# Order of SP's loads, ring of chunks and place of the bias sum in a fused attention, expert and attention kernel

## The chip, the cores and the metric

One core of a Trainium2 chip runs one program. Its engines are TensorE (PE), VectorE (DVE), ScalarE (ACT) and GpSimd (POOL); SyncE (SP) issues nearly all plain DMAs, POOL the indirect ones. The metric is the device time of one execution in microseconds.

## What is computed

x is 16 batches of 256 rows of 256 numbers, all float32. Four residual steps follow each other:

```
x = x + xattn0(layernorm(x), ctx)            # 16 heads of 16, context of 120 rows
x = x + ffn0(layernorm(x))                   # 0.5*gelu(x@shared_W+shared_b) + the two best of
                                             # 8 experts (256 -> 1024 -> 256), then layernorm*gamma+beta
x = x + xattn1(layernorm(x), ctx, ctx, mask) # one head of 256, masked softmax
x = x + ffn1(layernorm(x))                   # blocks of 32 rounded to a 6-bit grid, times
                                             # the weight rounded alike, plus a bias of 256
```

## The kernel before

The order of each engine's work is written out by hand; engines meet at semaphores only. Each queue is in order: whatever stands behind a wait on SP or POOL waits with it.

**Attention stage** (`attention_phase`). Cycles b = -2 to 15, one batch each, as two tiles of 128 rows, t = 2b and 2b+1. In cycle b PE, DVE, ACT and POOL work on batch b, prepare batch b+1 (transposes, keys, queries) and finish tiles t-3 to t-1: `residual(t)` on POOL (L782) adds the rows of x that `load_residual` (L639) fetched to a_xres; `stats2` on DVE (L1094) needs it, `add_beta` (L785) follows on POOL, `store_x2` (L646) on SP waits for that. SP also loads x and context, one sixteenth of the expert weights w1 and w2 per cycle (`load_expert_weights`, 512 KB each), and stores normalised rows (`store_xn2`) and the shared product (`store_shared`). From cycle 9 on POOL writes rows of 8 bytes into the experts' buckets (`routing.put`, L420), 128 a time.

**Hand-over.** In the last cycles and behind them calls through `starts` begin the expert stage: `slots` (L1401) on SP reads a register per expert tile and loads the rows' numbers to b_slots, part 0 for tiles 0 to 3, part 1 for 4 to 8; `gather` (L1479) on POOL fetches a tile's rows by them; `tile_weights` (L1638) on DVE copies an expert's w1 to b_w and waits, for tile 0, for all of w1 (L1641); `load_chunk` fetches shared rows for a gelu.

**Expert stage** (`expert_phase`). 71 tiles of 128 rows. Chunks of the shared product (16 of two tiles) go through a ring of CHUNK_RING buffers: load, gelu on ACT, store to ffn_rows. Results b_y (KEPT_Y buffers) are added to ffn_rows by an indirect DMA from tile 9 on. Four quarters of the routing are done in it, too.

**Last stage** (`second_phase`). Cycles c = -3 to 18, a batch each. `attended` (L2092) on DVE makes x4; its normalised form is rounded in blocks (`scales` on DVE, `to_blocks` on POOL, `round_blocks` on ACT, `scale_back` on POOL), transposed and multiplied by the weight on PE into c_f_ps. Ahead of that product ACT lays the bias into c_f_ps (`lay_bias`, L2215) and PE adds x4 to it (`start_result`, L2260).

## Time and profile before

| | |
|---|---|
| time, 3 runs | 1000.6, 1001.94, 1003.58 us (median 1001.94) |
| profiled execution | 1001.94 us, span 1000.2 us |
| mean granted TensorE clock | 0.986 of 2.4 GHz |
| busy: PE, DVE, ACT, POOL | 936.7, 530.0, 518.0, 494.5 us |
| HBM read, written | 56.74, 31.39 MB |
| PE in the experts: first and second product, 71 tiles | 266.2 us (L1562), 263.1 us (L1583) |

Attention takes the first 290 us, the experts go to about 840, the last stage takes the rest. Busy time of PE is modelled from the issue of its instructions, so that a full PE may still have room; the idle time that a row names ahead of an instruction, and what ended it, says more. A row of the timeline merges instructions of a kind in a row: start, duration, count, and in brackets the idle time of that engine before them.

### The profile page before, as it was taken

The page shows a single profiled execution, that of the slowest core. Times are in us where ns is not written, and L with a number is a line of the kernel's source. Part 1 is how long each engine was busy: PE and PEld are TensorE (multiplying, and loading weights), DVE is VectorE, ACT ScalarE, POOL GpSimd, SP SyncE. Part 2 cuts the span into 40 slices and gives each one's busy share as a digit, 9 for nine tenths or more (in the row PEclk, how much of TensorE's full clock was granted, in tenths as well). Part 3 has the DMA queues.
Part 4 walks back from the last instruction along what each step waited for, and adds up shares of the span by engine and source line. Part 5 has one row for each costly group of instructions (what it writes and reads, how often), then busy time and mean ns, then how long its engine had stood idle before and what let it go on. Part 6 is the DMA issues. An engine that isn't in the chain of part 4 may idle for free. (4 is left out here: it accounts for less than half of the span.)

```text
span 1000.2 us, 22041 instructions
## 1 busy us (share of the span) xinstructions
PE 936.7 (94%) x7133; PEld 799.8 (80%) x7133; DVE 530.0 (53%) x1300; ACT 518.0 (52%) x1310; POOL 494.5 (49%) x659
## 2 busy tenths in 40 slices
PE   5999999999979978989999999999999999899775
PEld 4777777776758967979999999999999998677553
DVE  2788898889863432442323232232323233799972
ACT  3777877777654623323333334333333334587774
POOL 2444344665653073755554444344444432477763
PEclk8999999999999998989999999999999999999999
DMA  6345564655443452443332222212122216523301
GB/s 203 109 138 164 152 192 133 154 159 142 128 117 107 158 103 54 30 41 50 59 54 43 38 44 29 36 33 43 32 44 32 42 30 172 156 76 112 99 33 43
DMA packets 90735, 89.58 MB, mean 90 GB/s; under 512 B 19808, under 2 KB 85792, under 8 KB 90496
## 3 DMA queue, kind: packets, MB, share of 16 engines
q1 hardware_dynamic: 74944, 69.48, 23.7%
q0 software_dynamic: 15680, 18.69, 12.9%
q8 instruction: 62, 1.02, 0.5%
q14 instruction: 49, 0.40, 0.2%
HBM read 56.74 MB, written 31.39 MB: 88 GB/s over the span
## 5 line engine op out<-in xcount | busy, mean ns | idle before, releaser
L1732 ACT ACTIVATE b_hiddenT<-b_H,b_b 128x128 f32<-128x128 f32 x568 | 161.9, 368 | 337.3 <-PE b_H L1562 302.0
L1562 PEld LDWEIGHTS b_H<-b_rowsT,b_w 128*128 128x128 f32 x2272 | 265.3, 192 | 9.0 <-issue 5.3
L1562 PE MATMUL b_H<-b_rowsT,b_w 128*128 128x128 f32 x2272 | 266.2, 275 | 4.5 <-issue 4.5
L1583 PE MATMUL b_Y<-w_sb,b_hiddenT 128*128 x1136 | 263.1, 385 | 3.5 <-issue 3.3
L1583 PEld LDWEIGHTS b_Y<-w_sb,b_hiddenT 128*128 128x128 f32 x1136 | 213.6, 193 | 34.3 <-issue 7.6
L1500 POOL DMA_INDIRECT ffn_rows<-b_y,b_slots x71 | 139.4, 1963 | 192.3 <-DVE b_y L1667 122.8
L1663 DVE TENSOR_TENSOR b_y<-b_Y,b_b 128x256 f32<-128x256 f32 x71 | 30.1, 425 | 318.2 <-PE b_Y L1583 274.3
L1650 DVE COPY b_w<-w_sb 128x2048 f32 x71 | 87.5, 1233 | 36.9 <-issue 31.4
L1489 POOL DMA_INDIRECT b_rows<-xn_rows,b_slots x71 | 75.2, 1059 | 60.5 <-PE b_xT L1551 42.0
L1235 ACT COPY a_probsT<-a_T 120x512 f32<-120x512 f32 x128 | 74.8, 585 | 52.0 <-PE a_T L935 44.5
L420 POOL DMA_INDIRECT buckets<-r_pay,r_place x64 | 68.9, 1076 | 55.6 <-DVE r_place L410 34.4
L935 PE MATMUL a_T<-ident,a_probs 128*120 128x128 f32 x512 | 78.6, 282 | 1.7 <-ACT a_probs L1227 1.5
L1068 DVE TENSOR_REDUCE a_max<-a_S 128x8 f32<-128x960 f32 x64 | 73.5, 1149 | 8.6 <-PE a_S L915 8.3
L1076 DVE TENSOR_TENSOR a_probs<-a_S,a_max 128x960 f32<-128x960 f32 x64 | 73.2, 1144 | 0.9 <-issue 0.2
L935 PEld LDWEIGHTS a_T<-ident,a_probs 128*120 128x120 f32 x512 | 58.5, 140 | 13.9 <-issue 9.3
L1227 ACT ACTIVATE a_probs<-a_probs 128x960 f32<-128x960 f32 x64 | 64.4, 1007 | 7.5 <-DVE a_probs L1076 5.2
L782 POOL TENSOR_TENSOR a_x<-a_x,a_xres 128x256 f32<-128x256 f32 x32 | 24.4, 763 | 85.7 <-DVE a_x L1089 80.4
L949 PE MATMUL a_O<-a_probsT,a_vaug 120*32 120x128 f32 x1024 | 54.3, 285 | 0.4 <-ACT a_probsT L1235 0.3
L949 PEld LDWEIGHTS a_O<-a_probsT,a_vaug 120*32 120x32 f32 x1024 | 20.2, 108 | 29.0 <-issue 23.6
L915 PE MATMUL a_S<-a_kbd,a_qT 32*128 32x240 f32 x512 | 35.7, 394 | 0.8 <-ACT a_qT L1211 0.8
L984 PE MATMUL a_M<-a_wsg,a_xn2T 128*128 128x264 f32 x128 | 35.6, 401 | 0.2 <-ACT a_xn2T L1250 0.2
L2135 ACT ACTIVATE c_xn<-c_x,c_x_nb,c_x_rstd 128x256 f32<-128x256 f32 x64 | 34.8, 593 | 0.7 <-POOL c_x_nb L1976 0.7
(229 smaller groups left out, 1280.4 us busy)
## 6 DMA issues: line engine op xcount, KB each, us to landing
w_sb<-in_L_ffn_W SPq DMA_DIRECT2D x32, 512.0 KB
a_xin<-in_x SPq DMA_DIRECT2D x16, 256.0 KB
...
```

The costliest lines, as they stand in the source:

```text
L420: pool.indirect_dma_start(bucket_d, IndirectOffsetOnAxis(place[:, t, k:k + 1], 0), pay[:, t, k, :], None).then_inc(s_put[g // 2], 16)
L935: i = pe.transpose(T_ps[q % 2][0:CTX, j * P:(j + 1) * P], pr[q // 2][:, 4 * (q % 2) + j, :], ident[:])
L949: i = pe.matmul(O_ps[VB * j:VB * (j + 1), q * P:(q + 1) * P], vaug[t // 2 % 2][0:CTX, 4 * q + j, :], pT[q % 2][0:CTX, j, :], start=True, s ...
L1068: dve.tensor_reduce(mx[h][:].rearrange("p (r j) -> p r j", r=RG), scores_of(h), AX.X, ALU.max).then_inc(s_mx, 1)
L1076: dve.tensor_tensor(pr[h][:].rearrange("p (r j) c -> p r j c", r=RG), scores_of(h), mx[h][:].rearrange("p (r j) -> p r j", r=RG).unsqueeze ...
L1235: act.copy(pT[q % 2][0:CTX].rearrange("p j n -> p (j n)"), T_ps[q % 2][0:CTX, :]).then_inc(s_T, 1)
L1489: pool.indirect_dma_start(xg[n % AHEAD][:], None, xn2_d, IndirectOffsetOnAxis(iw[:].bitcast(I32)[:, n, 0:1], 0)).then_inc(s_x[n % AHEAD], 16)
L1500: pool.indirect_dma_start(acc_d, IndirectOffsetOnAxis(iw[:].bitcast(I32)[:, n, 0:1], 0), y[n % KEPT_Y][:], None, bounds_check=TOK + SPARE - 1,
L1562: j = pe.matmul(H_ps[i][:, c * P:(c + 1) * P], w1c[i][:, k * HID + c * P:k * HID + (c + 1) * P], xT[:, k * P:(k + 1) * P], start=(k == 0), ...
L1583: j = pe.matmul(y_ps[i][:, 0:D], hT[i][:, c * P:(c + 1) * P], w2_sb[:, bass.ds(e * (HB * D) + c * D, D)], start=(c == 0), stop=(c == HB - 1))
L1650: dve.tensor_copy(w1c[i][:], w1_sb[:, bass.ds(e * (KC * HID), KC * HID)])
L1732: j = act.activation(hT[i][:, c * P:(c + 1) * P], H_ps[i][:, c * P:(c + 1) * P], ACT.Gelu, bias=b1c[i][:, c:c + 1])
```

## The change

On SP: a cycle loads its expert weights for b and not b+2, the residual rows one tile later (t-1 and t for t and t+1), stores and chunk loads come ahead of `slots` and `load_b2`, and the residual rows of the last tile follow behind the loop. The ring has five chunks for six, each load of a chunk comes one place later, and the scale buffers that lay in the sixth have their own space. On POOL `gather(0)` moves ahead of three bucket puts; on DVE the weights of tile 1 are copied behind `stats2` of the last tile. Twelve y buffers for eleven. In the last stage POOL sums x4 and the bias (`add_bias`), PE starts the product with that sum, and ACT's copy of the bias and PE's first filling of c_f_ps go.

```diff
@@ -39,7 +39,7 @@
 EARLY_TILES = 24
 GROUPS = 4
 SPARE = P
-CHUNK_RING = 6
+CHUNK_RING = 5
 CHUNKS = 16
 CHUNK = TILES // CHUNKS * D
 EPS = 1e-5
@@ -688,34 +688,33 @@
                 sp.dma_start(wsg[:, :, D:SG], gate_w.rearrange("(k p) n -> p k n", p=P)
                              ).then_inc(s_wsg, 16)
 
-
-
             for b in CYCLES:
                 t = 2 * b
                 load_x(b + 2)
-                load_residual(t)
+                load_residual(t - 1)
                 store_x2(t - 2)
                 load_ctx(b + 2)
                 if b == CYCLES[0]:
                     load_weights()
-                load_residual(t + 1)
-                load_expert_weights(b + 2)
+                load_expert_weights(b)
+                load_residual(t)
+                store_shared(t - 3)
+                store_xn2(t - 1)
+                store_x2(t - 1)
+                store_xn2(t - 2)
+                store_shared(t - 2)
+                if 4 <= b < 7:
+                    routing.fill_buckets(sp, b - 4)
+                if b == 1:
+                    sp.dma_start(b1_rows[:], b1.rearrange("e (c p) -> (e c) p", p=P)).then_inc(s_b12, 16)
+                for c in {B - 4: (0, 1), B - 3: (2, 3), B - 2: (4,)}.get(b, ()):
+                    starts["load_chunk"](sp, c)
                 if b == B - 2:
                     starts["slots"](sp, 0)
                 if b == B - 1:
                     starts["load_b2"](sp)
                     starts["slots"](sp, 1)
-                store_shared(t - 3)
-                store_xn2(t - 1)
-                store_x2(t - 1)
-                store_xn2(t - 2)
-                store_shared(t - 2)
-                if b == 1:
-                    sp.dma_start(b1_rows[:], b1.rearrange("e (c p) -> (e c) p", p=P)).then_inc(s_b12, 16)
-                if 4 <= b < 7:
-                    routing.fill_buckets(sp, b - 4)
-                for c in {B - 5: (0, 1), B - 4: (2, 3), B - 3: (4, 5)}.get(b, ()):
-                    starts["load_chunk"](sp, c)
+            load_residual(TILES - 1)
             store_shared(TILES - 3)
             store_x2(TILES - 2)
             store_xn2(TILES - 2)
@@ -816,6 +815,8 @@
                 add_beta(t - 3)
                 inverse_std2(t - 2)
 
+                if b == B - 1:
+                    starts["gather"](pool, 0)
                 put_some(b, 3)
                 if 1 <= b < 5:
                     routing.constants(pool, b - 1)
@@ -824,8 +825,6 @@
                 inverse_std2(t - 1)
                 key_blocks(b + 1)
                 inverse_std1(b + 2)
-                if b == B - 1:
-                    starts["gather"](pool, 0)
                 put_some(b, 1 if b < FIRST_PUT + 4 else 3 if b == B - 1 else 2)
             assert placed[0] == 4 * GT
             residual(TILES - 2)
@@ -1167,9 +1166,9 @@
             t = TILES - 1
             keep_shared(t - 2)
             normalise2(t - 1)
-            starts["weights"](dve, 1)
             over_sums(t)
             stats2(t)
+            starts["weights"](dve, 1)
             keep_shared(t - 1)
             normalise2(t)
             routing.table(dve, 1, 3)
@@ -1330,7 +1329,7 @@
         NS = SLOT_TILES
         AHEAD = 4
         FIRST_ADD = CHUNKS // 2 + 1
-        KEPT_Y = FIRST_ADD + 2
+        KEPT_Y = FIRST_ADD + 3
         iw, xg, xT, b1T, b1c = (early[k] for k in ("iw", "xg", "xT", "b1T", "b1c"))
 
         PARTS = ((0, 4), (4, FIRST_TILES), (FIRST_TILES, 14), (14, 19), (19, EARLY_TILES),
@@ -1348,8 +1347,9 @@
                                 .rearrange("p (k d) -> p k d", k=KC) for i in range(5))
 
         vq, mg = wq, wk
-        am, sc, rsc = (spare[:, (CHUNK_RING - 1) * CHUNK + i * 2 * NB:
-                             (CHUNK_RING - 1) * CHUNK + (i + 1) * 2 * NB] for i in range(3))
+        am = sb("b_amax", [P, 2 * NB])
+        sc = sb("b_scale", [P, 2 * NB])
+        rsc = sb("b_rscale", [P, 2 * NB])
         H_ps = [ps(f"b_H{i}", [P, HID]) for i in range(2)]
         y_ps = [ps(f"b_Y{i}", [P, 2 * D]) for i in range(2)]
         x_ps = ps("b_xT", [P, 2 * D])
@@ -1806,7 +1806,7 @@
         nmax, psum_, rs = (ring("c_nmax", [P, 2], n=2), ring("c_prob_sum", [P, 2], n=2),
                            ring("c_rs", [P, 2], n=2))
         pT = ring("c_probsT", [P, 2, P], n=2)
-        x4, xn4 = ring("c_x4_", T2, n=2), ring("c_xn4_", T2, n=2)
+        x4, xn4, x4b = ring("c_x4_", T2, n=2), ring("c_xn4_", T2, n=2), ring("c_x4b", T2, n=2)
         am, sc, rsc = (ring("c_amax", [P, 2 * NB], n=2), ring("c_scale", [P, 2 * NB], n=2),
                        ring("c_rscale", [P, 2 * NB], n=2))
         vq, q8 = ring("c_vq", T2, n=2), ring("c_q8_", T2, FP8, n=2)
@@ -1976,6 +1976,15 @@
                     pool.tensor_tensor(g.nb[i][:], g.nm[i][:], g.rstd[i][:], ALU.mult
                                        ).then_inc(g.s_r, 1)
 
+            def add_bias(n):
+                if not exists(n):
+                    return
+                pool.wait_ge(s_x4, n + 1)
+                ge(pool, s_f_p, n - 1)
+                pool.tensor_tensor(x4b[n % 2][:], x4[n % 2][:],
+                                   fb[:].unsqueeze(1).broadcast_to(T2), ALU.add
+                                   ).then_inc(s_x4b, 1)
+
             def to_blocks(n):
                 if not exists(n):
                     return
@@ -2001,6 +2010,7 @@
                 scale_back(c - 2)
                 inverse_std(N4, c - 1, s_xn4)
                 inverse_std(N3, c + 1, s_xn3)
+                add_bias(c - 1)
                 to_blocks(c - 1)
                 inverse_std(NA, c + 3, s_x3)
 
@@ -2097,7 +2107,7 @@
                 dve.reciprocal(rs[i][:], psum_[i][:]).then_inc(s_rs, 1)
                 dve.wait_ge(s_rs, n + 1)
                 dve.wait_ge(s_o_p, n + 1)
-                ge(dve, s_f_p, n - 1)
+                ge(dve, s_x4b, n - 1)
                 ge(dve, s_xn4, n - 1)
                 for u in range(2):
                     j = dve.scalar_tensor_tensor(out=x4[i][:, u, :], in0=o_ps[:, u, :],
@@ -2211,15 +2221,6 @@
                 act.wait_ge(s_f_p, n + 1)
                 ge(act, s_ost[n % 2], 16 * (n // 2))
                 act.copy(o[n % 2][:], f_ps[:]).then_inc(s_o, 1)
-
-            def lay_bias(n):
-                if not exists(n):
-                    return
-                if n == 0:
-                    act.wait_ge(second["s_vec"], 32)
-                    act.wait_ge(s_fb, 1)
-                ge(act, s_o, n)
-                act.copy(f_ps[:], fb[:].unsqueeze(1).broadcast_to(T2)).then_inc(s_fb, 1)
 
             load_exp_and_log(nc, act)
             keep_context(0)
@@ -2236,7 +2237,6 @@
                 keep_probsT(c)
                 normalise_x3(c + 1)
                 keep_result(c - 2)
-                lay_bias(c - 1)
                 if late(n + 3) and n + 3 > EARLY:
                     keep_context(n + 3)
                 round_blocks(c - 1)
@@ -2260,12 +2260,11 @@
             def start_result(n):
                 if not exists(n):
                     return
-
-                pe.wait_ge(s_x4, n + 1)
-                pe.wait_ge(s_fb, n + 2)
+                pe.wait_ge(s_x4b, n + 1)
+                ge(pe, s_o, n)
                 pe.matmul(f_ps[:].rearrange("p u d -> p (u d)"), ident[:],
-                          x4[n % 2][:].rearrange("p u d -> p (u d)"),
-                          start=False, stop=False, skip_group_check=True)
+                          x4b[n % 2][:].rearrange("p u d -> p (u d)"),
+                          start=True, stop=False, skip_group_check=True)
 
             def linear(n):
                 if not exists(n):
@@ -2354,10 +2353,6 @@
                 values(n)
             for s, value in past["experts"]:
                 pe.wait_ge(s, value)
-
-            pe.matmul(f_ps[:].rearrange("p u d -> p (u d)"), ident[:],
-                      wdT[:].rearrange("p k d -> p (k d)"), start=True, stop=True,
-                      skip_group_check=True).then_inc(s_fb, 1)
             for c in CYCLES:
                 n = c + EARLY
                 turn_probs(c)
```

SP from the end of cycle 13 to the row numbers in cycle 14; first before (b_spare are the chunks, a_xres the residual rows, b_slots the row numbers of tiles 0 to 3):

```order
L659 DMA xn_rows<-a_xn_1 128x256
L650 DMA x_rows<-a_x_1 128x256
L659 DMA xn_rows<-a_xn_0 128x256
L666 DMA shared_rows<-a_shared 128x256
L1436 DMA b_spare<-shared_rows 128x2x256 x2
L643 DMA a_xres<-in_x 128x256
L650 DMA x_rows<-a_x_0 128x256
L643 DMA a_xres<-in_x 128x256
L1408 TENSOR_LOAD r_tile_row
L1408 ISA x2
L1409 ISA
L1409 DMA b_slots<-buckets 128x2
```

And now:

```order
L643 DMA a_xres<-in_x 128x256
L666 DMA shared_rows<-a_shared 128x256
L659 DMA xn_rows<-a_xn_1 128x256
L650 DMA x_rows<-a_x_1 128x256
L659 DMA xn_rows<-a_xn_0 128x256
L666 DMA shared_rows<-a_shared 128x256
L1436 DMA b_spare<-shared_rows 128x2x256
L1408 TENSOR_LOAD r_tile_row
L1408 ISA x2
L1409 ISA
L1409 DMA b_slots<-buckets 128x2
```

Before, the row numbers follow a residual load, ahead of the five stores of the cycle (not shown); now they follow these stores and a chunk load.

POOL at the start of cycle 15, around the residual of tile 29 (the second row of L782); first before:

```order
L782 TENSOR_TENSOR a_x_0<-a_x_0,a_xres 128x256
L791 TENSOR_TENSOR a_x_1<-a_x_1,a_beta 128x256
L772 TENSOR_SCALAR a_var_eps<-a_mv 128x1
L775 TENSOR_TENSOR a_rstd<-a_var_eps,a_minus_half 128x1
L420 DMA buckets<-r_pay,r_place 32896x2 x3
L782 TENSOR_TENSOR a_x_1<-a_x_1,a_xres 128x256
L791 TENSOR_TENSOR a_x_0<-a_x_0,a_beta 128x256
L772 TENSOR_SCALAR a_var_eps<-a_mv 128x1
L775 TENSOR_TENSOR a_rstd<-a_var_eps,a_minus_half 128x1
L1489 DMA b_rows<-xn_rows,b_slots 128x256
L420 DMA buckets<-r_pay,r_place 32896x2 x3
L782 TENSOR_TENSOR a_x_0<-a_x_0,a_xres 128x256
```

And now, where b_rows is the gather of tile 0's rows:

```order
L799 TENSOR_TENSOR a_kbd<-a_kT,a_head_mask 128x240 x2
L420 DMA buckets<-r_pay,r_place 32896x2 x2
L781 TENSOR_TENSOR a_x_0<-a_x_0,a_xres 128x256
L790 TENSOR_TENSOR a_x_1<-a_x_1,a_beta 128x256
L771 TENSOR_SCALAR a_var_eps<-a_mv 128x1
L774 TENSOR_TENSOR a_rstd<-a_var_eps,a_minus_half 128x1
L1489 DMA b_rows<-xn_rows,b_slots 128x256
L420 DMA buckets<-r_pay,r_place 32896x2 x3
L781 TENSOR_TENSOR a_x_1<-a_x_1,a_xres 128x256
```

The gather (L1489) stood behind residual(29) and now stands ahead of it and of three puts.

DVE behind attention's last cycle, where L1650 copies the weights of expert tile 1; first before:

```order
L1108 TENSOR_SCALAR a_xn_0<-a_x_0,a_mv,a_rstd 128x256
L1572 TENSOR_LOAD r_tile_expert
L1572 ISA x2
L1650 ISA
L1650 COPY b_w_1<-w_sb 128x2048
L1651 ISA
L1651 COPY b_b_1<-b_b1T 128x8
L1086 RECIPROCAL a_rinv<-a_M 128x16
L1089 TENSOR_TENSOR a_x_1<-a_M,a_rinv 128x256
L1098 BN_STATS a_bn<-a_x_1 128x6
L1100 BN_AGGR a_mv<-a_bn 128x2
```

And now:

```order
L1107 TENSOR_SCALAR a_xn_0<-a_x_0,a_mv,a_rstd 128x256
L1085 RECIPROCAL a_rinv<-a_M 128x16
L1088 TENSOR_TENSOR a_x_1<-a_M,a_rinv 128x256
L1097 BN_STATS a_bn<-a_x_1 128x6
L1099 BN_AGGR a_mv<-a_bn 128x2
L1572 TENSOR_LOAD r_tile_expert
L1572 ISA x2
L1650 ISA
L1650 COPY b_w_1<-w_sb 128x2048
L1651 ISA
L1651 COPY b_b_1<-b_b1T 128x8
```

The copy stood ahead of the last tile's attention result (L1089) and its statistics (L1098, L1100), and now stands behind them.

## Rows read from the trace of the kernel before

**Rows 1.** Busy time by stage: stretch, then busy us (count) of each engine, PEclk, DMA, GB/s

```profile
20.00:280.00 260.00, 256.40 (x2649) 189.90 (x2648) 218.13 (x473) 194.92 (x346) 133.27 (x249) 0.99 0.52 147
880.00:980.00 100.00, 85.91 (x472) 65.70 (x470) 88.25 (x302) 78.49 (x192) 71.51 (x148) 1.00 0.26 83
```

**Rows 2.** Timeline, the first 32 us: start us, us, engine line op, [idle before]

```profile
0.80 0.44 SPq L631 DMA_DIRECT2D a_xin<-in_x  x1
3.73 0.75 DVE L1053 BATCH_NORM_STATS2 a_bn<-a_xin 128x6 f32<-128x256 f32 x2 [3.73 <-DMA a_xin<-in_x]
8.81 0.37 SPq L631 DMA_DIRECT2D a_xin<-in_x  x1
15.15 0.76 DVE L1053 BATCH_NORM_STATS2 a_bn<-a_xin 128x6 f32<-128x256 f32 x2 [10.39 <-DMA a_xin<-in_x]
21.53 1.92 PE L935 MATMUL a_T<-ident,a_probs 128*120 128x128 f32 x8
31.70 1.04 PE L935 MATMUL a_T<-ident,a_probs 128*120 128x128 f32 x8
```

**Rows 3.** Busy time by stretch, around two falls of the clock

```profile
19.00:24.00 5.00, 5.00 (x28) 4.61 (x32) 1.65 (x2) 3.34 (x6) 0.00 (x0) 0.50 0.42 118
288.00:291.00 3.00, 2.64 (x13) 2.67 (x14) 2.14 (x9) 0.67 (x2) 1.22 (x2) 0.50 0.25 50
```

**Rows 4.** Timeline, SP in the middle of attention

```profile
108.55 0.33 SPq L650 DMA_DIRECT2D x_rows<-a_x  x1
```

**Rows 5.** Busy time by stretch, the same half cycle

```profile
110.00:116.00 6.00, 6.00 (x48) 4.76 (x40) 5.09 (x14) 4.59 (x8) 2.87 (x7) 1.00 0.71 231
```

**Rows 6.** Timeline, cycle 14 to 15: a store by SP, then POOL's next even residual

```profile
265.01 0.33 SPq L650 DMA_DIRECT2D x_rows<-a_x  x1
271.34 0.82 POOL L782 TENSOR_TENSOR a_x<-a_x,a_xres 128x256 f32<-128x256 f32 x1 [1.64 <-DVE a_x L1089]
```

**Rows 7.** Timeline, last cycles of attention, SP, POOL, DVE and PE

```profile
266.93 4.04 SPq L1409 DMA_DIRECT2D b_slots<-buckets  x4
272.87 2.00 SPq L650 DMA_DIRECT2D x_rows<-a_x  x1
274.00 1.07 POOL L420 DMA_INDIRECT buckets<-r_pay,r_place  x1 [0.19 <-issue]
280.35 0.73 POOL L782 TENSOR_TENSOR a_x<-a_x,a_xres 128x256 f32<-128x256 f32 x1 [2.73 <-DVE a_x L1089]
286.43 1.30 DVE L1650 COPY b_w<-w_sb 128x2048 f32 x1 [1.25 <-issue]
288.36 1.09 PE L961 MATMUL a_M<-ident,a_oT 128*128 128x128 f32 x4 [3.68 <-issue]
```

**Rows 8.** Timeline, behind the last cycle of attention

```profile
297.54 1.23 DVE L1650 COPY b_w<-w_sb 128x2048 f32 x1
299.68 0.72 POOL L782 TENSOR_TENSOR a_x<-a_x,a_xres 128x256 f32<-128x256 f32 x1 [5.57 <-DVE a_x L1089]
301.61 1.61 PE L1562 MATMUL b_H<-b_rowsT,b_w 128*128 128x128 f32 x13
```

**Rows 9.** Timeline, two and a half batches of the last stage

```profile
901.55 0.41 DVE L2070 SCALAR_TENSOR_TENSOR c_z<-c_zp_ps,c_bound 128x240 f32<-128x240 f32 x1
905.69 1.05 POOL L1985 TENSOR_TENSOR c_vq<-c_xn,c_rscale 128x512 f32<-128x512 f32 x1 [1.50 <-DVE c_rscale L2090]
906.32 0.59 ACT L2222 COPY c_f_ps<-c_fb 128x512 f32<-128x512 f32 x1
909.55 0.41 DVE L2070 SCALAR_TENSOR_TENSOR c_z<-c_zp_ps,c_bound 128x240 f32<-128x240 f32 x1
917.34 0.39 DVE L2070 SCALAR_TENSOR_TENSOR c_z<-c_zp_ps,c_bound 128x240 f32<-128x240 f32 x1
```

**Rows 10.** Timeline of PE around the stall in the expert stage

```profile
359.32 3.62 PE L1583 MATMUL b_Y<-w_sb,b_hiddenT 128*128 x16
379.89 5.27 PE L1583 MATMUL b_Y<-w_sb,b_hiddenT 128*128 x14 [0.64 <-issue]
```

2 lines of the change are left out of this document (1 added, 1 removed).

## The prediction

> **What bounds the kernel now.** I read the page first, then the busy time by stage, then the waits, then the timeline at the places that the diff touches. TensorE (PE) sets the pace of attention: between 20 and 280 us it is busy 256.4 of 260 us [rows 1]. In the last stage VectorE (DVE) does, with 88.3 of 100 us, while PE has 85.9 [rows 1]. In neither does a DMA engine set the pace, but single DMAs arrive just in time, and the change is mostly about those. So it is priced at four places: the first 25 us, the middle of attention, the hand-over to the experts at 265 to 305 us, and the last stage.
>
> The profiled execution took 1001.94 us around a span of 1000.2, and 1001.94 is also the median shown, so sums need no correction.
>
> **First 25 us: a gain.** Batch 0's input is issued at 0.80 us and read at 3.73, 2.93 us later. Batch 1's is issued at 8.81 and read only at 15.15, after 10.39 us in which DVE waited for it [rows 2]: 6.34 us, because weights stand ahead of it on SP's queue, two expert loads of 512 KB among them. The change starts those two cycles later. With the 2.93 us of the empty queue the input is there at 11.74, 3.4 us earlier. Behind it the next limit is the scores of batch 0, unmoved at 15.4 (own working from the order of DVE: max, subtract, exp, some 3.4 us), so PE's first probabilities come at 18.85 instead of 21.53 [rows 2]: 2.7 us. Between 19 and 24 us the granted clock is 0.50, that is 1.2 GHz, after PE had waited for this input [rows 3]. Eight transposes take 1.92 us there and 1.04 at 31.70, with the clock back at 2.4 GHz [rows 2]. If the wait goes, so does this: 0.9 us for them and about as much for the scores behind them, of which I take 1.3 in all, since part of it lies beside a wait for exp. Sum -4.0 us. Bounds: -4.5, and -1 if the clock falls anyway and the weights that are left hold the input up.
>
> **Middle of attention: a small loss.** `load_residual(t)` now stands behind the two expert loads. In a cycle whose x_rows store is issued at 108.55 [rows 4] DMA moves 231 GB/s from 110 to 116 us [rows 5]: 1.4 MB, which is what the loads and stores of that half cycle hold. With the residual third in that line it lands some 7.0 us after the x_rows store. It is needed 6.33 us after it in the tightest cycle (265.01 to 271.34, [rows 6]); my estimate over the cycles is 6.3 to 7.5 us, so the wait is 0 to 0.7 us. DVE waits behind GpSimd (POOL) then, and PE has up to half a microsecond of play in the early cycles and none in those with bucket puts. I take 1.5 us in all; bounds 0 (all absorbed) and 5 (0.7 us in half of 14 cycles).
>
> **Hand-over: the large term.** Three moves meet here. `slots(0)` goes behind the stores of cycle 14, the last of which waits for `add_beta(27)` and goes out at 272.87, taking 2.00 us; before, it was issued at 266.93, in 4.04 us [rows 7]. Now two stores and one chunk load follow (0.44 us each), 1.1 us for the first register load, then the same 4.04: issued by 281.3, landed at about 283.4 with the 2.93 us of rows 2 counted from the last issue. `gather(0)` goes ahead of three puts on POOL and waits for these slots. POOL is free for it at 273.8. So POOL stands 9.6 us, and behind it are the three puts (1.07 us each plus 0.30, the first at 274.00), `residual(29)`, `add_beta(28)` and the inverse of the deviation. After the gather's 1.1 us and the puts' 3.9, `residual(29)` starts at 288.7 instead of 280.35 [rows 7]: 8.3 us late. DVE's program has `stats2(29)` ahead of the last subtraction of tile 31, so exp and PE's last transposes move by it. On the same path stands the copy of the first expert's weights at 286.43: it waits for all of w1, and the last piece, formerly loaded two cycles before, is now issued behind `store_x2(28)`, after that late residual, at 290.6, and lands at 294.7 (4 us: x_rows, 512 KB, receipt). DVE would be there at 294.6. So the copy, `keep_shared(28)` and PE's step of 288.36 [rows 7] move by 8.5 us in all. Bounds: 6 (slots land 2 us sooner) and 11 (w1's last piece shares the queue with w2 and arrives later).
>
> Then the end of attention. `load_residual(31)` now stands behind `store_shared(28)`, b2 (1 MB) and five slot loads: 301.6 + 0.4 + 1.1 + 4.5, so issue at 307.7 and landing at 310.6. It was used at 299.68 [rows 8], 308.2 after the shift of 8.5: 2.4 us late. And the copy for tile 1 (297.54) moves from before `over_sums(31)` to behind `stats2(31)`, which waits for this residual: 310.6 + 0.7 + 0.6 + 0.7 (register load) + 1.4 = 313.9. PE's product of tile 1 began at 301.61, 310.1 after the shift. It would wait 3.8 us; I take 3.6, since the row has a little play. Bounds: 1.4 (the residual in time, the copy's move alone) and 5.
>
> Where PE stands for 3.68 us before 288.36 its clock goes to 1.2 GHz (0.50 between 288 and 291, [rows 3]). Now it stands for some 8 and then 4 us. The first fall is there already, the second is new: 3.7 us of products at half speed for a part of them, +1.0 us, bounds 0 and 3.
>
> **Ring of five, one more y buffer: nothing.** A chunk is loaded 7 us or more before its gelu, and the ring only moves loads by one place; DVE waits for a scatter once. If the cover went, one chunk's load (3 us) would show once.
>
> **Last stage: a small gain.** ACT no longer copies the bias (0.59 us per batch, at 906.32), PE's start product waits for a sum that POOL makes. POOL waits 1.50 us before each c_vq [rows 9], and the new sum stands there; the like of it, c_vq, takes 1.05 us on the same 128x512. So it fits, with 0.4 us to spare. ACT's copy costs nothing where DVE sets the pace. The period is 7.79 us in a batch without a context copy on ACT and 8.00 with one (z at 901.55, 909.55 and 917.34, [rows 9]); there the copy pushed the rounding back, and four or five batches are of that kind: 5 x 0.21, -1.0 us. Bounds -2 and +1.
> The Trainium skill ("SBUF — State Buffer", "Who interferes with whom") says that POOL and DVE share one port pair as an exclusive lock, and that a DVE operation with two SBUF inputs blocks fully behind a POOL operation that reads SBUF. By it the new sum, where it meets such an operation, costs up to 1.05 us a batch, 17 us in all. Here the two c_x additions before it end as POOL's small operations do, and the ones after it read PSUM, so the sum above stays as it is.
>
> Sum: -4.0 + 1.5 + 8.5 + 3.6 + 1.0 - 1.0 = +9.6, so 1011.5 us.
>
> **Rivals.**
> (a) *The ring takes a stall away.* At 359 to 385 us, when ten chunk stores, six chunk loads and 16 bucket puts meet, all three compute engines stand with nothing that the profile names. PE's second product of one tile starts at 359.32 and takes 3.62 us; that of the next ends at 385.16 [rows 10]. A tile takes 7.4 us of PE (266.2 and 263.1 us over 71 tiles, in the table), so 14.8 us are lost here. With a ring of five, loads wait for stores and the burst is spread. If it goes away whole: 1011.5 - 14.8 = 996.7, faster. It decides as soon as more than 9.6 of the 14.8 come back. Against it: the same bytes and the same puts stay, and only one load moves. The Trainium skill ("DMA: Bandwidth & Descriptors", "Specifications") says that transfers under 512 B are done as read-modify-write; a put moves 8 bytes a row, so by it the puts are the trouble and the stall stays.
> (b) *POOL's wait for the slots is hidden.* If the slots land before POOL is through with `residual(28)`, the 8.5 us go and the other terms stay: 1011.5 - 8.5 = 1003.0. For it: nothing in the slots' own data is late. Against: their issue would have to come 8 us sooner, and SP's queue is in order behind a store that the trace dates at 272.87.
> (c) *Late residuals on every tile.* If the queue is slower than 231 GB/s, each cycle loses 0.7 us or more: 5 to 8 us on top, 1018. For it: the play is under 1 us. Against: the tightest cycle is the exception.
> (d) *The port blocks DVE.* If the new POOL sum holds amax or the x4 steps, 0.5 us x 16 = 8 us on top of 1011.5, near 1019. Against: both read one SBUF operand at most.
>
> **How the numbers follow.** Forecast 0.56; (a) 0.14; (b) 0.12; (c) 0.11; (d) 0.07. A measurement of this kernel tells 0.3% (3 us) from no change. Of the forecast, (c) and (d) all is slower: 0.74; (b) lies mostly within 3 us: 0.10 same and 0.02 slower; (a) is faster for the larger part: 0.12, 0.01 same, 0.01 slower. Sum: faster 0.12, same 0.11, slower 0.77. The range of 8 in 10 runs from 999, which leaves out the part of (a) in which nearly all of the stall goes, to 1020, which holds (c) and (d).
>
> **What would show it.** Right: PE's fourth block begins near 17.5 us and its clock stays at 2.4 GHz at 19 to 24 us; POOL's first gather of rows has 9 us of idle time ahead and ends on the slots' DMA; PE idles 8 us in the last cycle of attention, and again for 3 to 4 us before the product of tile 1; tile products at a distance of 7.25 us later, starting some 10 us later; batches of the last stage at 7.8 us. Wrong: a POOL idle time under 4 us before that gather, a stall near 370 us of less than 8 us, a period over 8.0 us at the end.

## The result and the profile after

The changed kernel takes 1035.49 us (median of four runs, 1027.02 to 1041.34) where the kernel before takes 1001.49: a ratio of 1.033, 95% interval 1.0255 to 1.0406. I had forecast 1011.5, in a range from 999 to 1020. The direction was right; the loss is 34 us where I had 9.6.

The profiled execution has a span of 1034.9 us. Six milestones, read in the timeline of both kernels, show where it went. The pieces are: to the queries of batch 1; from there to those of batch 15 (the middle of attention); to the first b_y (the hand-over); to the first c_z (the experts); from the first to the last c_z; and the rest.

| us | start | middle | hand-over | experts | last stage | rest |
|---|---|---|---|---|---|---|
| before | 29.5 | 238.6 | 44.6 | 550.6 | 116.1 | 20.8 |
| after | 25.8 | 253.8 | 60.5 | 552.1 | 119.6 | 23.1 |
| difference | -3.8 | +15.3 | +15.8 | +1.6 | +3.6 | +2.2 |
| predicted | -4.0 | +1.5 | +12.1, clock +1.0 | 0 | -1.0 | |

The waits of the changed kernel (engine, line, what for: us in total, times, longest) name the middle at once. Before, these additions never waited for a DMA:

```profile
POOL a_x L781 <- DMA a_xres<-in_x: 62.8, 15, 7.9
POOL a_x L781 <- DVE a_x L1088: 47.7, 14, 6.3
POOL b_rows L1489 <- DMA b_slots<-buckets: 9.3, 1, 9.3
```

**Start.** The rows that answer to [rows 2, 3], from the timeline and the busy time by stretch:

```profile
8.93 0.37 SPq L631 DMA_DIRECT2D a_xin<-in_x  x1
11.76 0.75 DVE L1052 BATCH_NORM_STATS2 a_bn<-a_xin 128x6 f32<-128x256 f32 x2 [6.87 <-DMA a_xin<-in_x]
19.06 1.19 PE L934 MATMUL a_T<-ident,a_probs 128*120 128x128 f32 x8 [1.54 <-ACT a_probs L1226]
19.00:24.00 5.00, 4.51 (x56) 2.87 (x56) 3.63 (x5) 3.94 (x9) 1.13 (x2) 1.00 0.70 231
```

The input is there at 11.76 for 15.15 (I had 11.74), PE turns the probabilities at 19.06 (I had 18.85), and the clock stays at 2.4 GHz. How much of the 3.8 us comes from the change is less clear than this pair of executions makes it look. Four kernels below have no edit in the start at all (e3, e5, e6, e7), and reach the queries of batch 1 at 26.8, 29.4, 26.4 and 28.4 us. A part of this scatter goes with the clock. It fell in the kernel before (0.50 from 19 to 24 us, [rows 3]) and did not in e3:

```profile
19.00:24.00 5.00, 4.73 (x55) 3.34 (x54) 3.63 (x5) 4.24 (x7) 1.13 (x2) 1.00 0.63 179
```

**Middle.** SP and POOL around the residual rows of tile 17:

```profile
167.62 0.45 SPq L666 DMA_DIRECT2D shared_rows<-a_shared  x1
169.41 0.38 SPq L631 DMA_DIRECT2D a_xin<-in_x  x1
169.84 0.47 SPq L643 DMA_DIRECT2D a_xres<-in_x  x1
178.36 0.72 POOL L781 TENSOR_TENSOR a_x<-a_x,a_xres 128x256 f32<-128x256 f32 x1 [6.48 <-DMA a_xres<-in_x]
```

Read the second and third rows together: SP stood 1.3 us before the load of x, and only then could issue the residual load, 8.5 us ahead of the addition that waited for it. Before, this load was issued 13.8 us ahead. POOL stands 6.48 us, and the cycle is 4 us longer. At tiles 19 and 27 POOL stands 6.08 and 6.18 us; these three cycles make 12.5 of the 15.3 us.

**Hand-over.** The timeline rows that answer to [rows 7, 8], in order of time:

```profile
290.57 4.06 SPq L1409 DMA_DIRECT2D b_slots<-buckets  x4
296.80 1.08 POOL L1489 DMA_INDIRECT b_rows<-xn_rows,b_slots  x1 [9.34 <-DMA b_slots<-buckets]
302.55 0.43 DVE L1097 BATCH_NORM_STATS2 a_bn<-a_x 128x6 f32<-128x256 f32 x1 [7.54 <-POOL a_x L781]
303.59 0.43 SPq L671 DMA_DIRECT2D w_sb<-in_L_ffn_W  x1
310.47 1.23 DVE L1650 COPY b_w<-w_sb 128x2048 f32 x1 [3.97 <-issue]
312.32 1.09 PE L960 MATMUL a_M<-ident,a_oT 128*128 128x128 f32 x4 [5.87 <-DVE logits L1122]
325.59 0.72 POOL L781 TENSOR_TENSOR a_x<-a_x,a_xres 128x256 f32<-128x256 f32 x1 [7.54 <-DMA a_xres<-in_x]
329.00 5.42 PE L1562 MATMUL b_H<-b_rowsT,b_w 128*128 128x128 f32 x32 [3.21 <-DVE b_b L1651]
301.00:315.00 14.00, 3.79 (x17) 3.42 (x18) 7.52 (x16) 3.67 (x6) 6.67 (x9) 0.52 0.47 105
```

POOL stands 9.34 us before gather(0), DVE 7.54 behind it. Then comes a wait of 3.97 us on DVE before the copy of the first expert's weights. The row calls it "issue", but the last piece of w1 was issued at 303.59, 6.9 us before. In e1 and e11, which differ in the cycle of these weights alone, the same wait is 4.85 and 1.24 us. At the end PE waits 3.21 us for tile 1's weights, and the product takes 5.42 us for 3.73 before, with a mean granted clock of 0.72 from 329 to 335 us.

**Last stage.** DVE's c_scale, first in the kernel before, then in the changed one, and POOL's new sum beside it:

```profile
928.55 0.17 DVE L2086 TENSOR_SCALAR c_scale<-c_amax 128x16 f32<-128x16 f32 x1
```

```profile
954.71 0.40 DVE L2080 SCALAR_TENSOR_TENSOR c_z<-c_zp_ps,c_bound 128x240 f32<-128x240 f32 x1
957.31 1.28 POOL L1984 TENSOR_TENSOR c_x4b<-c_x,c_fb 128x512 f32<-128x512 f32 x1
957.46 0.69 DVE L2093 TENSOR_REDUCE c_amax<-c_xn 128x16 f32<-128x512 f32 x1 [0.21 <-ACT c_xn L2145]
958.18 0.45 DVE L2096 TENSOR_SCALAR c_scale<-c_amax 128x16 f32<-128x16 f32 x1
962.72 0.40 DVE L2080 SCALAR_TENSOR_TENSOR c_z<-c_zp_ps,c_bound 128x240 f32<-128x240 f32 x1
```

c_scale starts at 958.18 and ends at 958.63, when the sum has ended (958.59): 0.28 us longer than without it. DVE has little idle time in a batch (busy 7.51 us from 946 to 954), so batches take 8.0 us, also those that took 7.73 before. Where the sum stands later, c_scale is held longer:

```profile
997.59 1.27 POOL L1984 TENSOR_TENSOR c_x4b<-c_x,c_fb 128x512 f32<-128x512 f32 x1
998.16 0.73 DVE L2096 TENSOR_SCALAR c_scale<-c_amax 128x16 f32<-128x16 f32 x1
```

The last interval between two c_z is 8.86 us for 7.72, with c_scale at 0.17 and a mean clock of 0.81 (1003 to 1012 us): 1.1 of the 3.6 us are not the sum beside c_scale.

### The profile page after: what moved, and what is told of

It is laid out like the page before. It is cut to its first block, busy times and chain, and to the rows that moved or that the text cites. A ratio compares the mean times of both kernels' runs of the same rounds, so it can differ in the third digit from the quotient of the medians.

```text
span 1034.9 us, 22048 instructions
## 1 busy us (share of the span) xinstructions
PE 944.5 (91%) x7131; PEld 805.1 (78%) x7131; DVE 532.5 (51%) x1300; ACT 509.8 (49%) x1294; POOL 512.5 (50%) x675
## 3 DMA queue, kind: packets, MB, share of 16 engines
q0 software_dynamic: 15680, 18.69, 12.1%
## 4 chain that ended last, share of the span: by engine, by line
PE 68%; DVE 9%; DMA 8%; issue 4%; ACT 4%; POOL 3%; SPq 3%; another core or an unknown queue 1%; DVEq 0%; POOLq 0%; ACTq 0%
PE b_H L1562 24%; PE b_Y L1583 23%; DMA a_xres<-in_x 4%; PE a_T L934 4%; PE a_O L889 3%; PE a_O L948 3%; PE a_S L914 2%; DVE c_x_bn L2023 2%; DMA ffn_rows<-b_y,b_slots 2%; PE b_xT L1551 1%; PE a_M L983 1%; ACT c_xn L2145 1%; ACT c_probs L2190 1%; DVE c_centred L2036 1%; PE a_M L960 1%
## 5 line engine op out<-in xcount | busy, mean ns | idle before, releaser
L1562 PEld LDWEIGHTS b_H<-b_rowsT,b_w 128*128 128x128 f32 x2272 | 269.6, 195 | 20.7 <-issue 10.1
L1562 PE MATMUL b_H<-b_rowsT,b_w 128*128 128x128 f32 x2272 | 272.2, 278 | 13.9 <-ACT b_rowsT L1739 6.0
L1583 PE MATMUL b_Y<-w_sb,b_hiddenT 128*128 x1136 | 260.3, 382 | 1.5 <-issue 1.3
L1489 POOL DMA_INDIRECT b_rows<-xn_rows,b_slots x71 | 78.0, 1099 | 72.7 <-PE b_xT L1551 45.6
L1650 DVE COPY b_w<-w_sb 128x2048 f32 x71 | 87.5, 1233 | 39.9 <-issue 36.1
L1234 ACT COPY a_probsT<-a_T 120x512 f32<-120x512 f32 x128 | 74.9, 585 | 51.5 <-PE a_T L934 44.1
L420 POOL DMA_INDIRECT buckets<-r_pay,r_place x64 | 66.5, 1040 | 57.5 <-DVE r_place L410 37.0
L2275 PE MATMUL c_f_ps<-c_wdT,c_xdT 128*128 128x256 f32 x128 | 33.7, 411 | 1.4 <-ACT c_xdT L2216 1.4
```

Of the source, the lines that this page charges most:

```text
L420: pool.indirect_dma_start(bucket_d, IndirectOffsetOnAxis(place[:, t, k:k + 1], 0), pay[:, t, k, :], None).then_inc(s_put[g // 2], 16)
L1234: act.copy(pT[q % 2][0:CTX].rearrange("p j n -> p (j n)"), T_ps[q % 2][0:CTX, :]).then_inc(s_T, 1)
L1489: pool.indirect_dma_start(xg[n % AHEAD][:], None, xn2_d, IndirectOffsetOnAxis(iw[:].bitcast(I32)[:, n, 0:1], 0)).then_inc(s_x[n % AHEAD], 16)
L1562: j = pe.matmul(H_ps[i][:, c * P:(c + 1) * P], w1c[i][:, k * HID + c * P:k * HID + (c + 1) * P], xT[:, k * P:(k + 1) * P], start=(k == 0), ...
L1583: j = pe.matmul(y_ps[i][:, 0:D], hT[i][:, c * P:(c + 1) * P], w2_sb[:, bass.ds(e * (HB * D) + c * D, D)], start=(c == 0), stop=(c == HB - 1))
L1650: dve.tensor_copy(w1c[i][:], w1_sb[:, bass.ds(e * (KC * HID), KC * HID)])
```

## The experiments

Fourteen kernels were run. Ratios are to the kernel before on the same chip; the pieces in us are the table's, of one profiled execution each.

| edit | us | ratio, 95% | start | middle | hand-over | experts | last |
|---|---|---|---|---|---|---|---|
| after, residual rows ahead (e1) | 1014.7 | 1.0145, 1.0106 to 1.0184 | 25.9 | 238.7 | 58.9 | 547.0 | 121.5 |
| after, gather(0) back (e2) | 1024.0 | 1.0212, 1.0151 to 1.0274 | 27.8 | 251.3 | 54.0 | 550.3 | 118.3 |
| after, both (e10) | 1003.0 | 1.0036, 1.0012 to 1.0059 | 26.3 | 238.3 | 46.6 | 544.8 | 119.6 |
| after, rows and weights ahead (e11) | 1009.3 | 1.0095, 1.0068 to 1.0122 | 28.1 | 238.3 | 54.7 | 547.5 | 118.5 |
| before, residual rows late (e12) | 1014.3 | 1.0141, 1.0111 to 1.0171 | 26.7 | 251.6 | 44.8 | 550.0 | 116.0 |
| e12, puts behind the residual (e13) | 1024.6 | 1.0193, 1.0148 to 1.0237 | 29.0 | 253.4 | 51.2 | 550.9 | 116.1 |
| e12, residual load before x (e14) | 1004.4 | 1.0003, 0.9972 to 1.0034 | 27.0 | 239.2 | 47.5 | 548.4 | 116.1 |
| before, sum on POOL (e3) | 1003.8 | 1.0037, 1.0011 to 1.0064 | 26.8 | 238.4 | 44.9 | 546.7 | 119.6 |
| e3, sum behind c_vq (e5) | 1022.7 | 1.0177, 1.0145 to 1.0209 | 29.4 | 241.0 | 44.0 | 556.3 | 131.8 |
| before, weights later (e4) | 1002.4 | 1.0003, 0.9979 to 1.0027 | 25.6 | 238.7 | 50.0 | 546.0 | 116.1 |
| before, weights caught up (e8) | 1002.6 | 0.9985, 0.9957 to 1.0013 | 25.5 | 238.7 | 44.2 | 552.9 | 116.0 |
| before, ring of five (e6) | 1001.8 | 0.9975, 0.9944 to 1.0007 | 26.4 | 238.8 | 44.4 | 548.4 | 116.0 |
| before, puts spread (e7) | 989.4 | 0.9856, 0.9826 to 0.9886 | 28.4 | 239.6 | 44.1 | 543.2 | 116.1 |
| e7 and e8 together (e9) | 987.3 | 0.9877, 0.9856 to 0.9897 | 26.4 | 238.3 | 44.6 | 538.6 | 116.0 |

**e1: residual rows a tile ahead again.**

```diff
-                load_residual(t - 1)
+                load_residual(t)
...
-                load_residual(t)
+                load_residual(t + 1)
...
-            load_residual(TILES - 1)
```

> The changed kernel, but each cycle of attention again loads the residual rows of tiles t and t+1 in the places where it now loads those of t-1 and t, and the load behind the loop goes; all else stays changed. Theory R (the residual rows of the odd tiles, now issued 3 to 5 us ahead of their use instead of 14, hold POOL and with it the whole cycle): no idle time of POOL before L781 ends on the DMA of a_xres in the middle of attention, the queries of batch 15 start at 265 us instead of 279.6, the wait before tile 1's product shrinks by 2 us, and the whole takes 1035 - 15 - 2 = 1018 us. Rival S (the slow DMAs behind the bucket puts are to blame whatever stands behind them): the same cycles still lose 4 us each, 1030 or more. Rival W (the expert weights, loaded two cycles later, are what disturbs the middle of attention): no change, 1034 to 1036.

No addition waits for a residual load now, the middle is as long as before, and the ratio falls from 1.033 to 1.0145, some 18.5 us where 17 were expected. Theory R holds.

**e2: gather(0) back behind inverse_std1.**

```diff
-                if b == B - 1:
-                    starts["gather"](pool, 0)
                 put_some(b, 3)
...
+                if b == B - 1:
+                    starts["gather"](pool, 0)
```

> The changed kernel with gather(0) back behind inverse_std1 in cycle 15, all else changed. Theory G (POOL stands 9.3 us for the row numbers, and residual(29) and the whole end of attention with it): POOL's idle time before residual(29) falls to 2 to 4 us; but the row numbers land at 296.8, so the gather in its old place still waits some 3 us and the last piece of w1, issued behind the store of tile 28, is some 8 us earlier: 1035 - 8 = 1027 us. Rival W1 (the copy of the first expert's weights waits for the last piece of w1 in any case): that copy stays near 310 us and the time falls by under 3 us.

The hand-over shrinks by 6.4 us and the time by 11.5, with wide intervals; 8 was expected, and theory G holds. Its detail does not: the gather itself waits no more (0.20 us), but residual(29) waits 5.91 us for its rows, which are still loaded late.

**e3: the last stage's part alone, on the kernel before.** The diff is that of `second_phase` in the change, on ACT, POOL and PE:

```diff
-                lay_bias(c - 1)
...
+                add_bias(c - 1)
                 to_blocks(c - 1)
...
-                          x4[n % 2][:].rearrange("p u d -> p (u d)"),
-                          start=False, stop=False, skip_group_check=True)
+                          x4b[n % 2][:].rearrange("p u d -> p (u d)"),
+                          start=True, stop=False, skip_group_check=True)
```

> The kernel before with the last stage's part alone: POOL sums x4 and the bias, ACT's copy of the bias and PE's first filling of c_f_ps go. Theory P (POOL's sum runs beside DVE's c_scale, which takes 0.44 instead of 0.17 us in the changed kernel, and so a batch without a context copy takes 8.0 instead of 7.74 us): the period is 8.0 us in every batch, +0.27 x 6 = +1.6 us; with the clock's fall in the last two batches that the changed kernel has, up to +5: 1003 to 1006 us. Rival N (the last stage loses only because attention ended late or because the clock fell by chance): 1000 to 1002 us, as before. What I had predicted was -1.

A period of 8.0 us in twelve batches and +3.5 us over all 15 intervals, of which 1.1 again in the last, at a lower clock; a ratio of 1.0037: theory P, not my -1.

**e4: expert weights two cycles later, on the kernel before.**

```diff
-                load_expert_weights(b + 2)
+                load_expert_weights(b)
```

> The kernel before with one edit: a cycle loads the expert weights for b and not for b+2. Theory E (the two expert loads in the first cycles are what delays batch 1's input, and nothing else depends on their time): the queries of batch 1 start at 25.8 instead of 29.5 us, the last piece of w1 lands by 288, the copy of the first expert's weights moves from 286.4 by at most 2 us: 1001.5 - 3.5 + 1 = 999, between 997 and 1000. Rival L (the last piece of w1 and w2 arrives too late for the first expert tile, or the loads, now in the cycles with bucket puts, disturb them): 1001 to 1006.

Against the one profile of the kernel before the start gains 3.9 us and the hand-over loses 5.4; the time is the same to 0.3%. The loss is not a wait for w1: the copy of its first expert's weights came at 287.67 behind 1.25 us of idle time, as before. In this execution ACT and DVE stood still between 271 and 275 us:

```profile
275.33 0.42 DVE L1122 TENSOR_TENSOR a_shared<-a_M,a_shared_b 128x256 f32<-128x256 f32 x1 [2.96 <-remote]
275.27 0.59 ACT L1243 COPY a_oT<-a_O 128x512 f32<-128x512 f32 x1 [4.55 <-remote]
```

Neither theory had this; it looks like the experts' stall in small. Whether the later weights bring it about was not settled.

**e5: e3 with the sum behind c_vq.**

```diff
-                add_bias(c - 1)
                 to_blocks(c - 1)
+                add_bias(c - 1)
```

> The kernel before with the last stage's part alone, as in the run of the bias sum, but POOL makes the sum behind c_vq and not ahead of it. Theory P (the sum, a POOL operation that reads two tiles of 128x512, costs only where it runs beside DVE's c_scale): c_scale takes 0.17 us again, a batch takes 7.74 us with and without a context copy, so that the last stage is 2 us shorter than before and 3.5 shorter than with the sum ahead: 998 to 999.5 us. Rival Q (the period is 8.0 us because c_xd and what follows wait for POOL, wherever the sum stands): behind c_vq the sum delays c_xd instead, the period is 8.0 us or more, 1003 to 1008 us.

Theory P's time is wrong and rival Q's direction right, with more loss than it said: a batch takes 9.0 us. c_scale is back at 0.17 us in every batch, so the sum beside it is what held it in e3. But now PE waits for the sum and DVE for PE:

```profile
937.60 1.12 PE L2265 MATMUL c_f_ps<-c_x4b,ident 128*128 128x512 f32 x2 [1.16 <-POOL c_x4b L1984]
939.65 0.41 DVE L2080 SCALAR_TENSOR_TENSOR c_z<-c_zp_ps,c_bound 128x240 f32<-128x240 f32 x1 [0.77 <-PE c_zp_ps L2325]
```

**e6: ring of five chunks and twelve y buffers, on the kernel before.** The scales get their own buffers as in the change; the first chunk loads keep their cycles.

```diff
-CHUNK_RING = 6
+CHUNK_RING = 5
...
-                for c in {B - 5: (0, 1), B - 4: (2, 3), B - 3: (4, 5)}.get(b, ()):
+                for c in {B - 5: (0, 1), B - 4: (2, 3), B - 3: (4,)}.get(b, ()):
...
-        KEPT_Y = FIRST_ADD + 2
+        KEPT_Y = FIRST_ADD + 3
```

> The kernel before with a ring of five chunks for six and twelve y buffers for eleven, all else as before. My prediction: nothing, 999 to 1002 us, with the stall of some 15 us from 362 us on in its place. Rival A (the ring takes the stall away, the case (a) of the prediction): 986 to 992 us. Rival B (the ring lengthens the stall, which in the changed kernel is some 7 us longer at its worst): 1005 or more.

The prediction's "nothing" holds to the interval, and rival (a), in which the ring takes the stall away (986 to 992 us), falls: the profile still has it, with ACT standing 5.5 and 13.5 us.

**e7: bucket puts of the expert stage spread.**

```diff
-        PUT_AT = {6: THIRD, 10: LAST}
+        PUTS = (3, 3, 3, 3, 2, 2, 3, 3, 2, 2, 2, 2, 2)
...
-                for at, g in PUT_AT.items():
-                    if at <= n < at + 4:
-                        first = g * routing.GT + 2 * (n - at)
-                        puts = [(first + j // 2, j % 2) for j in range(4)]
+                if 6 <= n < 6 + len(PUTS):
+                    first = 4 * routing.GT + sum(PUTS[:n - 6])
+                    puts = [(j // 2, j % 2) for j in range(first, first + PUTS[n - 6])]
```

> The kernel before, but the 32 bucket puts of the expert stage are spread: 3, 3, 3, 3, 2, 2, 3, 3, 2, 2, 2, 2, 2 in tiles 6 to 18, where four stood in each of tiles 6 to 13. Theory D (the stall of 15 us comes with the rows of 8 bytes, which hold up other DMAs, the fetching of instructions among them, when many are under way together): the stall shrinks by a quarter to a half, 994 to 998 us. Rival C (the stall comes with the burst of chunk stores and loads, or with anything else at that place): it stays, 999 to 1002. Rival F (the puts do the harm one by one): the same sum of lost time in more pieces, 999 to 1003.

14 us faster than before in the same runs, more than the 994 to 998 us that theory D gave, and nearly as much as the stall that I had sized at 14.8. That ACT and DVE stand with PE in this stall of the kernel before these rows show:

```profile
371.58 0.42 DVE L1663 TENSOR_TENSOR b_y<-b_Y,b_b 128x256 f32<-128x256 f32 x1 [11.36 <-remote]
381.47 2.17 ACT L1732 ACTIVATE b_hiddenT<-b_H,b_b 128x128 f32<-128x128 f32 x8 [15.75 <-remote]
```

In the profiled execution, its slowest run (996.2), a part of the stall is still there. The busy time from 356 to 386 us (PE first) in the kernel before, then with the puts spread:

```profile
356.00:386.00 30.00, 19.75 (x108) 15.88 (x106) 7.26 (x22) 6.13 (x20) 18.57 (x18) 0.83 0.50 90
```

```profile
356.00:386.00 30.00, 24.19 (x153) 22.59 (x153) 8.67 (x27) 8.69 (x29) 19.53 (x17) 0.89 0.53 103
```

PE has 4.4 us more of work in it, and DMA moves no less. Behind the window DVE stands twice more (7.0 us before 397.5, 5.9 before 407.3), as rival F has it, so this profile alone would not decide; e9, a run of ordinary length with the same puts, does. From 345 to 440 us, in the kernel before and in e9:

```profile
345.00:440.00 95.00, 81.76 (x528) 73.46 (x528) 36.55 (x102) 33.99 (x106) 55.67 (x48) 0.94 0.43 67
```

```profile
345.00:440.00 95.00, 90.28 (x601) 82.03 (x600) 41.57 (x111) 33.64 (x112) 68.15 (x56) 0.96 0.45 72
```

PE has 8.5 us more of work there (e8 alone, with the dense puts, 80.1). So it is the density of the puts that matters, theory D. By which path they stop PE, DVE and ACT at once no run shows.

**e8: weights from cycle 0 on, caught up in cycles 2 and 3.**

```diff
-                load_expert_weights(b + 2)
+                for part in {-2: (), -1: (), 0: (0,), 1: (1,), 2: (2, 3), 3: (4, 5)}.get(b, (b + 2,)):
+                    load_expert_weights(part)
```

> The kernel before, but the expert weights are loaded from cycle 0 on instead of -2, two parts in each of cycles 2 and 3, and from cycle 4 on as before. Theory E (late weights gain 3.8 us at the start, and the kernel with all weights two cycles later lost them again only because the last piece of w1 came late to the first expert tile): queries of batch 1 at 25.7 us, of batch 15 at 264.3, the copy of the first expert's weights at 282.7, 1000.3 - 3.8 = 996.5 us. Rival K (what is gained ahead of the experts is given back at the stall or in another wait behind it): 999 to 1002.

The first expert result comes 4.4 us earlier (308.3 for 312.7), the hand-over costs nothing, and the ratio is 0.9985. Its interval, 0.9957 to 1.0013, holds both rival K (nothing gained) and theory E's 3.8 us (0.9962). And 3.8 us is too much to ask for: over the sixteen profiles of this study the queries of batch 1 start at 26.2 us in the mean with late weights (seven kernels) and at 27.9 with early ones (nine), 1.7 us apart. The two cannot be told from each other here.

**e9: e7 and e8 together.**

> The kernel before with two edits together: the 32 bucket puts of the expert stage spread over tiles 6 to 18, and the expert weights from cycle 0 on with two parts in cycles 2 and 3. Theory D+E (the 3.8 us that late weights gain at the start were given back in the stall, which is shorter with spread puts): 987 + 0 to -4, 984 to 988 us. Rival K (the start's gain is lost wherever it goes): 989 to 991 as with the puts alone.

987.3 us, a ratio of 0.9877, against 989.4 and 0.9856 with the puts alone: the intervals overlap, so what e8 adds is not told. Either is faster than both kernels of this study.

**e10: e1 and e2 together.**

> The changed kernel with both the residual rows loaded a tile earlier again and gather(0) in its old place. If the two causes add up: middle of attention as before (queries of batch 15 at 264.6 us) and the hand-over some 6.5 us shorter than with the residual rows alone, 1014.7 - 6.5 = 1008 us. Rival (the copy of the first expert's weights, which waits for the last piece of w1, takes the place of the gather's wait): 1012 to 1015 us.

1003.0 us, below both the 1008 expected and the rival's 1012 to 1015. In the whole time the two causes add up: the ratio falls by 0.0185 and 0.0118 one by one, by 0.0294 together. The hand-over is 12.3 us shorter than in e1, where 6.5 were expected from e2. There residual(29) came behind its late rows; with both edits it starts 12.0 us behind the queries of batch 15, for 17.2 in e2, and the last piece of w1, which waits for tile 28's store behind it, is issued at 278.71 (286.79 in e1). The row numbers are issued as in e1 (274.03 for 274.10); POOL only comes to the gather later, and stands less:

```profile
281.24 1.08 POOL L1488 DMA_INDIRECT b_rows<-xn_rows,b_slots  x1 [2.13 <-DMA b_slots<-buckets]
284.00 1.23 DVE L1649 COPY b_w<-w_sb 128x2048 f32 x1 [2.54 <-issue]
```

Of the change this kernel keeps the late weights, the late row numbers, tile 1's copy, the ring and the sum; together they cost 0.4%, as much as the sum alone (e3).

**e11: e1 with the weights two cycles earlier.** e1's diff and `load_expert_weights(b + 2)`.

> The changed kernel with the residual rows a tile earlier again and the expert weights two cycles earlier again, gather(0) stays changed. Theory: the start loses its 3.8 us again, POOL still stands some 9.5 us before gather(0), and the copy of the first expert's weights no longer waits for w1 and comes some 2 us earlier behind the queries of batch 15: 1014.7 + 3.8 - 2 = 1016.5 us. Rival (the w1 piece is what sets the hand-over, the gather's wait lies beside it): 1008 to 1011 us.

Faster than e1 by 5 us and not slower by 2: my theory was wrong, the rival's time is right and its mechanism half. The gather's wait is untouched; what goes is the wait for w1 behind it:

```profile
281.93 1.08 POOL L1488 DMA_INDIRECT b_rows<-xn_rows,b_slots  x1 [9.77 <-DMA b_slots<-buckets]
292.88 1.28 DVE L1649 COPY b_w<-w_sb 128x2048 f32 x1 [1.24 <-issue]
```

In e1 the copy's row reads [4.85 <-issue]. So of e1's hand-over (14.3 us over before) w1 costs 4.2 (58.9 to 54.7) and the rest 10.1. That is nearly all the gather's wait: tile 1's copy is still late in e10, and the whole hand-over is there only 2.0 us longer than before.

**e12: the residual rows late, alone, on the kernel before.** The reverse of e1's diff; the second load stays ahead of the expert weights.

> The kernel before with the residual rows alone loaded a tile later: t-1 in the first place of a cycle, t in the second, which here stays ahead of the expert weights, and the last tile's behind the loop. Theory R (the load one tile later is the loss, not its place behind the expert weights, which was all that I had priced): the middle of attention is 13 to 16 us longer, 1015 to 1018 us. Rival (behind the weights is what counts): 1002 to 1005 us, of which the last tile's late residual is 2.

Theory R: +13.0 us in the middle, though no residual load stands behind expert weights, and 1014.3 us where it gave 1015 to 1018. The waits name the same cause:

```profile
POOL a_x L783 <- DMA a_xres<-in_x: 42.5, 8, 7.5
```

**e13 and e14: why the load is that late.** Both start from e12. e13 is

```diff
-                put_some(b, 3)
                 if 1 <= b < 5:
                     routing.constants(pool, b - 1)
                 residual(t - 1)
                 add_beta(t - 2)
                 inverse_std2(t - 1)
+                put_some(b, 3)
```

and e14 is

```diff
-                load_x(b + 2)
                 load_residual(t - 1)
+                load_x(b + 2)
```

> The kernel before with the residual rows loaded a tile later, as in the run with that alone (1014.3 us), and on POOL the cycle's three bucket puts moved from ahead of residual(t-1) to behind it and inverse_std2(t-1). Theory M (the load lands 7 to 8 us after its issue in the cycles with three puts and under 5 in the others because the puts' DMAs are in flight beside it): the cycles of tiles 17, 19 and 27 no longer lose 4 us each, 1003 to 1007 us. Rival X (the 256 KB of x in front on the same queue, or the four stores, hold it up): the same cycles lose as much, 1012 to 1016 us; since the puts now stand ahead of the keys' work, up to 3 us more.

> The kernel before with the residual rows loaded a tile later, and the first residual load of a cycle ahead of the load of x instead of behind it. Theory M (the puts hold the load up): the load still takes 6 us or more in the cycles with three puts, 1010 to 1014 us. Rival X (the 256 KB of x in front are to blame): the load lands in 3 to 4 us and the cycles lose under 1 us, 1002 to 1006 us.

From issue to use the loads of tiles 17, 19, 21, 23 and 27 took 7.8, 7.2, 6.0, 6.8 and 7.4 us in e12, each awaited by its addition. With the puts away (e13) it is 3.7, 5.7, 5.2, 3.5 and 4.6, and only tile 23's was still awaited, so the others landed sooner than that. Tile 17's in e12, then in e13:

```profile
169.45 0.47 SPq L643 DMA_DIRECT2D a_xres<-in_x  x1
177.29 0.72 POOL L783 TENSOR_TENSOR a_x<-a_x,a_xres 128x256 f32<-128x256 f32 x1 [5.91 <-DMA a_xres<-in_x]
```

```profile
173.29 0.47 SPq L643 DMA_DIRECT2D a_xres<-in_x  x1
176.96 0.73 POOL L783 TENSOR_TENSOR a_x<-a_x,a_xres 128x256 f32<-128x256 f32 x1 [5.89 <-DVE a_x L1090]
```

The puts in flight do hold them up, as theory M says. But the ratio rises to 1.0193 instead of falling. Three puts, 3.9 us of POOL, now stand ahead of the keys, as rival X had warned; that this is where the time goes is likely and not shown by a run of its own. With the load first (e14) it is 5.4, 7.0, 5.3, 7.2 and 5.5. Two of these were awaited, tiles 19 and 27: the one landed 0.1 us sooner after its issue than in e12, the other 1.9. Yet the ratio falls from 1.0141 to 1.0003, the whole loss. The issues around tile 19's load say why:

```profile
183.87 0.45 SPq L643 DMA_DIRECT2D a_xres<-in_x  x1
186.52 0.38 SPq L631 DMA_DIRECT2D a_xin<-in_x  x1
```

The load of x goes out 2.65 us later, since it waits for PE to have turned the batch before (`s_xnT_p`). In e12 the residual load stood behind that wait. So rival X named the right edit for a reason that is half right: it is the wait in front on SP's queue more than the 256 KB. The edit moves the load ahead of both at once, so that the shares are read from these rows and not from a run.

## Why the prediction was wrong

**The failed step: the middle of attention, +1.5 forecast, +15.3 measured.** Under "Middle of attention: a small loss" I priced one of the two loads of a cycle, `load_residual(t)` behind the two expert loads. The other is `load_residual(t - 1)`, at the head of the cycle. It moves by a whole tile, from some 14 us ahead of its use to between 3 and 8.5, behind the wait of `load_x`, and in the cycles with puts a landing takes longer. I set a load against its use for the even tiles only [rows 6]. e12 shows that this alone costs 13.0 us in the middle, e1 that with the rows ahead again nothing of the middle's loss is left. The term that I did price can be read only roughly: the middle of the changed kernel is 2.2 us longer than e12's, but e2, with the same code there, has 251.3 us, 0.3 less. Rival (c) had the direction, at half the size and for the reason of the queue's speed.

**Hand-over: right mechanism, +15.8 for 12.1 and 1.0 of clock.** Row numbers behind the stores, POOL standing before gather(0) (9.34 us, I had 9.6), residual(29) late behind it: as forecast. The term that was mis-sized is the last piece of w1. I took 4 us from its issue to its landing, so that DVE would be there at the same time; it took 6.9, and DVE waited 3.97. So PE's step, counted from the queries of batch 15, moved by 12.5 us (312.32 - 279.61 for 288.36 - 268.10), not 8.5, and past my bound of 11. Tile 1's product is another 3.4 us late (3.6 forecast). The clock fell as forecast and cost that product 1.7 us, but nothing of the 15.8: the first b_y follows the product's start by 11.1 us in both kernels, since before PE stood twice behind it, 0.71 and 0.55 us.

**Start: right mechanism, and luck in the number** (-3.8 for -4.0). The input does come 3.4 us sooner. But the kernel before had the fall of the clock in its profile, and e3 and e6, with the same start, did not and were there 2.7 and 3.1 us sooner; over all profiles late weights gain 1.7 us. Whether that reaches the total e4 and e8 are too coarse to tell.

**Last stage: wrong sign, +3.6 for -1.0.** Of this, 1.1 us is the last batch at a lower clock; e2 and e11, with the same last stage and without it, have +2.3 and +2.5. I asked whether the sum fits POOL's idle time, and it does, though it takes 1.28 us and not 1.05; I did not ask what runs on DVE in that time. I named rival (d) and set it aside since the DVE operations there read one SBUF operand at most. The rows show c_scale held until the sum ends, 0.27 us a batch, while the reduce c_amax is not held (0.69 us in both). The Trainium skill ("SBUF — State Buffer", "Who interferes with whom") counts a `tensor_scalar` among the operations that can enter the mode with two ports and then wait for GpSimd whole, and a `tensor_reduce` among those that never do; both agree with these rows. I had used only the part on two inputs. c_scale is a `tensor_scalar`.

**Ring and y buffers: right**, by e6, and rival (a) is out. Its stall is real, but spreading the puts takes it away (e7), not the ring. I had also put ten chunk stores and six chunk loads into the stall, 359 to 385 us; most were issued before it (the last load at 350.95), and within it are two stores, no chunk load, and 12 puts.

**Rest, +2.2 us:** between 1026 and 1031 us the granted clock is 0.50 in the changed kernel; half of the other profiles have such a rest of 22.5 us or more too, among them e7 (23.1 us, and 0.50 from 986 to 991), which has none of the change's edits. So it does not hang on the change.
